# A mixture of experts after windowed attention: the first product in plain float32 on two row halves, without split operands, and the routing steps at other places

## The chip, the cores and the metric

The kernel runs on one core of one Trainium2 chip. Its engines are TensorE (PE in the profile; PEld is its weight load), VectorE (DVE), ScalarE (ACT), GpSimd (POOL) and the queue of SyncE (SP), which issues most transfers. Each follows its own list of instructions in order, and they meet at semaphores. The metric is the device time of one execution in microseconds; the profile's span runs from the first to the last instruction of one profiled execution.

## The reference, cut to what matters

Four sequences of 750 rows of 64 numbers go through three stages, each added to the last. First a windowed additive attention leaves 742 rows. Then comes a layer norm and a softmax attention over all 742 rows. Last is a dense mixture of eight experts, of which each row uses the two likeliest:

```python
logits = xf @ gate_w + gate_b                  # xf: 4*742 normalised rows x 64, gate_w 64 x 8
probs = jax.nn.softmax(logits, axis=-1)
top2_vals, top2_idx = jax.lax.top_k(probs, 2)
cw = zeros((N, 8)).at[arange(N)[:, None], top2_idx].add(top2_vals)
for w1, b1, w2, b2, we in zip(W1, B1, W2, B2, cw.T):     # W1 8 x 64 x 128, W2 8 x 128 x 64
    h = gelu(xf @ w1 + b1)
    out = out + we[:, None] * (h @ w2 + b2)
```

The kernel computes every expert for every row and multiplies by the weight, which is zero for six of the eight.

## The kernel before, in words

Each batch's 742 rows are padded to 756, six tiles of 126. The attention's score loop has 24 slots (`B * NT`, batch by batch). In slot n TensorE turns the softmax's output (`probs_up`, L1168), computes the scores of slot n + 2 (`split_mm`, L976), and for each group of three slots the product with the values (`values`, L1179) and the row product that adds its two halves (`values_rows`, L1189). VectorE adds the bias and takes the maximum (`scores`, L657), ScalarE takes the exponential (L916) and copies the turned tiles out (L924).

After a batch's attention its rows need a norm and a routing. These steps are the `post` functions, and four tables say where each engine does them: `PE_POST`, `ACT_POST`, `DVE_POST`, `POOL_POST`. A plain number there is a slot of the score loop (a half, such as 22.5, stands just before that slot's values), and `x(k)` is the place of expert product k. VectorE has 28 parts for each batch: 0 to 2 are sums, 3 to 7 moments (L545 to L557), 8 the normalisation (six instructions, L710), 9 and 10 the low part of the turned rows (L718), 11 to 27 the routing (logits with bias, two maxima, softmax, weights into `cws`, L758). TensorE's five steps are two triples of transposes (L1204), the logits, and two triples that turn the weights (L1219); all go through PSUM bank 7, and each waits until the one before has been read. GpSimd adds the attention to its input (L399 to L402) and takes powers (L405).

The first expert products take half a batch (378 columns) and one expert at a time: `up(k)`, k = 0 to 63, into banks 0 to 3 in turn. ScalarE applies the gelu (L966). `down(k)` is the second product (L1251), even and odd experts in the two column halves of banks 4 and 5, four at a time, six products behind. VectorE multiplies by the gates (`gated`, L784) and frees the bank; GpSimd adds over pairs of experts (L413); `y_rows` sums the halves (L1259) every eight experts. The gates of a batch go to memory and come back spread over 64 partitions (`gates`, queue of SP).

Operands in float32r lose low bits, so the kernel splits them. The first half of the partitions of `nS` holds the high part of a row, the second half the low part, and every weight has a high and a low matrix:

```python
split_mm(ps[:, k % 4, 0:HALF], [(w1_h[:, e, :], x), (w1_l[:, e, :], x)]).then_inc(up_mm, 1)
```

The weights are split by GpSimd (L353, L356) after it has taken the powers for the attention's norm (L363). VectorE then normalises batch 2 (`normalize`, L625), and behind that, in `first_splits`, adds the bias to batch 0's values (L599), which frees the bank that TensorE's next transposes need. A product in plain float32 is two instructions of TensorE in the trace, whether as `down`, `values` or the first stage's L984; one in float32r is one.

Of the kernel before, what the change touches and what calls it, by code (L numbers as in the profile page):

```python
# [37 lines left out]
GT = 3  # L38
# [22 lines left out]
def audio_tower(nc, xrow, xcol, w_qry, w_key, tok_v, tok_b, ln1_g, ln1_b, qkv_w, qkv_b, rtable, scale,  # L61
# [5 lines left out]
    with ExitStack() as ctx:  # L67
# [10 lines left out]
        def f32(t):  # L78

            return t.bitcast(F32)  # L80
# [58 lines left out]
        hS = sb("hS", [128, B, NP], F32R)  # L139
        kS = sb("kS", [128, B, NP], F32R)  # L140
# [19 lines left out]
        nS = hS  # L160
# [19 lines left out]
        prep_dve, prep_mm, prep_act, prep_pool = sem("prep_dve"), sem("prep_mm"), sem("prep_act"), sem("prep_pool")  # L180
# [21 lines left out]
        pool_chain, post_dve, nS_h, nS_l, lg_shift, lg_exp, cw_done, cw_h = (  # L202
            sem("pool_chain"), sem("post_dve"), sem("nS_h"), sem("nS_l"), sem("lg_shift"),
# [17 lines left out]
        def x(*slots):  # L221
# [15 lines left out]
        assert all(sum(p[0] == b for ps in DVE_POST.values() for p in ps) == 28 for b in range(B))  # L237

# [92 lines left out]
        def _(pool):  # L331
# [19 lines left out]
            def split(hi, lo, src, after=None):  # L351

                nc.gpsimd.tensor_copy(hi, src).then_inc(prep_pool, 1)  # L353
                n[0] += 1
                pool.wait_ge(prep_pool, n[0])
                return nc.gpsimd.tensor_tensor(lo, src, f32(hi), ALU.subtract)  # L356

            n = [0]
            pool.wait_ge(const_set, 1)
            for j in range(2):  # L360
# [954 lines left out]
```

## Time and profile before

| | |
|---|---|
| median of three runs | 253.75 us (253.53 to 254.94) |
| the profiled execution itself | 255.92 us |
| its span | 254.1 us |
| mean granted clock of TensorE | 0.889 of 2.4 GHz |
| TensorE busy with products | 203.5 us, 80% of the span |
| VectorE, ScalarE, GpSimd busy | 142.5, 131.9 and 59.7 us |

Products are pipelined and their ends are modelled, so a busy TensorE isn't one at its peak. In a timeline row the first number is the start, the second the time from the first instruction's start to the last one's end; the time that a row takes of its engine is the start of the next row less its own. What a row waited for stands in brackets, with the idle time before it.

### The profile page before, as it was taken

What the parts mean: (1) busy time and instruction counts of PE and PEld (TensorE: products, weight loads), DVE (VectorE), ACT (ScalarE), POOL (GpSimd) and SP (SyncE); (2) the same over time, 40 slices, a digit from 0 to 9 for tenths busy, and PEclk for the clock granted to TensorE, in tenths of its full rate; (3) what the DMA queues carried; (4) which work ended last, traced back from release to release, by engine and by line L of the source; (5) the groups of instructions that cost most, each with busy time, mean ns of one, the idle gap of its engine ahead of it and who ended that gap; (6) DMA issues with size and microseconds to landing.
All of it is one profiled execution on the core that took longest, in us unless ns stands there. A gap on an engine that the chain in (4) does not pass through costs nothing.

```text
span 254.1 us, 3566 instructions
## 1 busy us (share of the span) xinstructions
PE 203.5 (80%) x1192; PEld 141.7 (56%) x1192; DVE 142.5 (56%) x396; ACT 131.9 (52%) x248; POOL 59.7 (23%) x84
## 2 busy tenths in 40 slices
PE   6846969984689778999989728965979689799982
PEld 5422339974689655776756513552645347466641
DVE  3669664568747543456777680069647435744440
ACT  2373752356225477778766612265628446755530
POOL 3000000228700000024260160017231212333341
PEclk9998899999558999999999955697779589999996
DMA  4150580000000000000000000900380019216701
GB/s 133 17 126 12 115 123 0 3 0 1 3 0 0 0 0 3 0 1 3 1 0 4 0 0 16 224 11 0 82 166 0 3 34 196 50 36 137 136 0 30
DMA packets 16899, 10.58 MB, mean 42 GB/s; under 512 B 11188, under 2 KB 16500, under 8 KB 16882
## 3 DMA queue, kind: packets, MB, share of 16 engines
q1 hardware_dynamic: 16402, 10.34, 20.0%
q8 instruction: 9, 0.15, 0.3%
q10 hardware_dynamic: 480, 0.03, 0.1%
q14 instruction: 8, 0.07, 0.1%
HBM read 9.51 MB, written 0.86 MB: 41 GB/s over the span
## 4 chain that ended last, share of the span: by engine, by line
PE 54%; DVE 26%; issue 8%; ACT 7%; POOL 2%; DMA 1%; POOLq 0%; SPq 0%; DVEq 0%; ACTq 0%
PE ps L976 17%; PE ps L1251 8%; PE ps L1179 6%; PE ps L1168 6%; DVE ts L327 5%; PE ps L1219 2%; PE ps L1259 2%; PE ps L1072 2%; DVE n L625 2%; ACT pT L924 2%; DVE n L710 2%; PE ps L1075 2%; ACT ts L835 2%; PE ps L1189 2%; PE ps L1020 2%
## 5 line engine op out<-in xcount | busy, mean ns | idle before, releaser
L966 ACT ACTIVATE ts<-ps,b1s 128x378 f32<-128x378 f32 x64 | 33.4, 576 | 23.6 <-PE ps L976 23.5
L657 DVE CUSTOM_DVE_ANT_0 ts<-ps,hankel 126x742 f32<-126x742 f32 x24 | 22.2, 930 | 23.4 <-PE ps L976 23.3
L916 ACT ACTIVATE xT<-ts,nmax 126x742 f32<-126x742 f32 x24 | 22.0, 915 | 17.9 <-DVE nmax L657 17.8
L1251 PE MATMUL ps<-ts,w2s 128*64 128x378 f32 x128 | 27.9, 558 | 0.5 <-DVE kbuf L784 0.5
L976 PE MATMUL ps<-hS,w_h 128*128 128x378 f32 x64 | 26.4, 412 | 0.5 <-ACT ts L966 0.5
L1168 PE MATMUL ps<-ident,xT 126*126 126x126 f32 x144 | 20.3, 277 | 6.6 <-ACT pT L924 5.8
L1168 PEld LDWEIGHTS ps<-ident,xT 126*126 126x126 f32 x144 | 15.4, 141 | 14.7 <-ACT xT L916 10.1
L976 PE MATMUL ps<-kS,qk 128*126 128x372 f32 x96 | 22.0, 352 | 0.8 <-DVE vals L599 0.8
L976 PE MATMUL ps<-hS,w_l 128*128 128x378 f32 x64 | 22.5, 352 | 0.0
L1179 PE MATMUL ps<-pT,vals 126*64 126x378 f32 x96 | 21.8, 571 | 0.7 <-DVE qbuf L673 0.5
L924 ACT ACTIVATE pT<-ps 126x378 f32<-126x378 f32 x48 | 20.3, 474 | 0.8 <-PE ps L1168 0.8
L976 PEld LDWEIGHTS ps<-hS,w_h 128*128 128x128 f32 x64 | 13.0, 203 | 12.5 <-ACT ts L966 6.5
L1020 PE MATMUL ps<-ts,v 128*64 128x378 f32 x72 | 14.4, 539 | 6.5 <-ACT ts L835 6.5
L399 POOL TENSOR_TENSOR ln<-ln,half_neg 126x6 f32<-126x6 f32 x4 | 5.3, 1328 | 56.9 <-DVE ln L699 56.9
L835 ACT ACTIVATE ts<-ts 128x2295 f32<-128x2295 f32 (+1 forms) x8 | 13.1, 1638 | 7.1 <-DVE ts L327 6.9
L413 POOL TENSOR_TENSOR kbuf<-kbuf 128x378 f32<-128x378 f32 x12 | 10.8, 900 | 25.3 <-DVE kbuf L784 24.8
L363 POOL TENSOR_TENSOR ln<-ln,half_neg 126x12 f32<-126x12 f32 x2 | 4.6, 2278 | 51.7 <-DVE ln L557 51.7
L327 DVE TENSOR_TENSOR ts<-qbuf,kbuf 128x765 f32<-128x765 f32 x18 | 16.0, 946 | 0.5 <-ACT kbuf L823 0.5
L413 POOL TENSOR_TENSOR ts<-ts 128x378 f32<-128x378 f32 x12 | 10.8, 903 | 21.8 <-DVE ts L784 21.5
L976 PEld LDWEIGHTS ps<-kS,qk 128*126 128x126 f32 x96 | 15.4, 188 | 0.9 <-issue 0.9
L1251 PEld LDWEIGHTS ps<-ts,w2s 128*64 128x64 f32 x128 | 8.5, 151 | 11.7 <-issue 9.4
L1219 PE MATMUL ps<-ident,cws 126*72 126x126 f32 x24 | 6.0, 381 | 11.0 <-DVE cws L758 10.8
(175 smaller groups left out, 403.6 us busy)
## 6 DMA issues: line engine op xcount, KB each, us to landing
gb<-gate_rows SPq DMA_DIRECT2D x8, 378.0 KB, 6.2
qk<-gate_rows SPq DMA_DIRECT2D x8, 378.0 KB, 6.3
xT<-in_x_columns SPq DMA_DIRECT2D x2, 375.0 KB, 3.5
hankel<-table_ext SPq DMA_DIRECT2D x1, 675.3 KB
xr<-in_x SPq DMA_DIRECT2D x4, 157.5 KB
out<-h SPq DMA_DIRECT2D x4, 157.5 KB
w1s<-in_L_ffn_W SPq DMA_DIRECT2D x2, 256.0 KB
w2s<-in_L_ffn_W SPq DMA_DIRECT2D x1, 256.0 KB
```

Of the source, the lines that this page charges most:

```text
L327: return eng.tensor_tensor(ts[:, k % TS, r, :].rearrange("p (g i) -> p g i", i=WIN), q, key.to_broadcast([128, GROUPS, WIN]), ALU.add)
L413: ins = nc.gpsimd.tensor_tensor(yg[n % 2][:, 0, :], yg[n % 2][:, 0, :], yg[n % 2][:, q, :], ALU.add)
L657: nc.vector.tensor_tensor_reduce(out=sc[:, i % 2, :].rearrange("p (h m) -> p h m", h=2), in0=s, in1=bias, scale=-1.0, scalar=BIG, op0=ALU. ...
L835: nc.scalar.activation(t, t, ACT.Tanh).then_inc(tanh_w, 1)
L916: nc.scalar.activation(pr[:, i % 2, 0:NW], sc[:, i % 2, :], ACT.Exp, bias=nmax[:, i % 2:i % 2 + 1], scale=-1.0, accum_out=rsum[:, i:i + 1] ...
L924: nc.scalar.activation(pT[:, g % 2, 3 * h:3 * h + 3, t, :], ps[0:P, 4 + h, 0:HALF].rearrange("p (m n) -> p m n", n=P), ACT.Copy).then_inc( ...
L966: nc.scalar.activation(ge[:, k % RG, :], ps[:, k % 4, 0:HALF], ACT.Gelu, bias=b1s[:, k % E:k % E + 1]).then_inc(gelu_done, 1)
L976: ins = mm(o, a, b, start=start and n == 0, stop=stop and n == len(pairs) - 1)
L1020: ins = mm(ps[C * h:C * h + C, 2 * j, 0:HALF], v9[:, res, :], ts[:, k % TS, r, c0:c0 + HALF], start=res == 0, stop=res == WIN - 1)
L1168: ins = tp(ps[0:P, 4 + m // 3, P * (m % 3):P * (m % 3) + P], pr[:, i % 2, P * m:P * m + P], ident[0:P, 0:P])
L1179: ins = mm(ps[side:side + C, 6, 0:GT * P], vals[:, b, m, :], pT[:, g % 2, m, :, :].rearrange("p t n -> p (t n)"), start=(m < 2), stop=(m > ...
L1251: mm(ps[side:side + C, 4 + k // 2 % 2, 0:HALF], w2s[:, k % E, :], ge[:, k % RG, :], start=True, stop=True).then_inc(down_mm, 1)
```

## The change

The first expert product and the logits use the float32 rows and weights as they are. `nS` is a tensor of its own that holds the whole rows in both halves of the partitions; even experts read partitions 0 to 63, odd ones 64 to 127, each into its own bank. The split weights, the splits on GpSimd and the low parts on VectorE are gone, so that VectorE has 26 parts. Routing steps have other places, and the last group of the attention's values goes to bank 4 instead of waiting for bank 6.

```diff
-        gate_h, gate_l = sb("gate_h", [128, E], F32R), sb("gate_l", [128, E], F32R)
-        w1_h, w1_l = sb("w1_h", [128, E, H], F32R), sb("w1_l", [128, E, H], F32R)
+        nS = sb("nS", [128, B, NP])
-        nS = hS
-        PE_POST = by_slot((16, 18, 20, 22.5, 23), x(0, 1, 3, 7, 8), x(10, 11, 14, 21, 22), x(24, 25, 29, 36, 37))
-        ACT_POST = by_slot((17, 19, 21, 23, 23), x(1, 2, 4, 8, 9), x(11, 12, 16, 22, 23), x(25, 26, 31, 37, 38))
-        DVE_POST = by_slot((9,) * 3 + (13,) * 5 + (15, 17, 19) + (21,) * 8 + (22,) * 9,
-                           (15,) * 3 + (19,) * 5 + (21,) + x(0, 1) + x(3) * 3 + x(4) * 5 + x(5) * 5 + x(6) * 4,
-                           (21,) * 3 + x(2) * 5 + x(7, 11, 13) + x(15) * 3 + x(17) * 5 + x(18) * 5 + x(19) * 4,
-                           x(3) * 3 + x(12) * 5 + x(17, 26, 27) + x(30) * 3 + x(32) * 5 + x(33) * 5 + x(34) * 4)
-        POOL_POST = by_slot((9, 14), (15, 20), (21,) + x(2), x(3, 13))
+        PE_POST = by_slot((14, 14.5, 15.5, 18.5, 19.5), (20, 20.5, 21.5) + x(3, 5), x(7, 9, 11, 18, 20), x(22, 24, 27, 34, 36))
+        ACT_POST = by_slot((14, 15, 16, 19, 20), (20, 21, 22) + x(4, 6), x(8, 10, 13, 19, 21), x(23, 25, 29, 35, 37))
+        DVE_POST = by_slot((9,) * 3 + (11,) * 5 + (13,) + (16,) * 4 + (17,) * 6 + (18,) * 7,
+                           (15,) * 3 + (17,) * 5 + (19,) + (22,) * 4 + (23,) * 6 + x(0) * 7,
+                           (22,) * 3 + x(1) * 5 + x(4) + x(12) * 3 + x(13) * 5 + x(14) * 5 + x(15) * 4,
+                           x(5) * 3 + x(12) * 5 + x(16) + x(28) * 3 + x(29) * 5 + x(30) * 5 + x(31) * 4)
+        POOL_POST = by_slot((9, 12), (15, 18), (22,) + x(2), x(5, 13))
...
-                if j == 0:
-                    pool.wait_ge(ffnw_in, FFNW)
-                    split(gate_h[:, :], gate_l[:, :], gatew[:, :])
-            for half in (slice(0, E // 2), slice(E // 2, E)):
-                low = split(w1_h[:, half, :], w1_l[:, half, :], w1s[:, half, :])
-            low.then_inc(prep_pool, 1)
+            pool.wait_ge(ffnw_in, FFNW)
...
-                elif part < 11:
-                    h = part - 9
-                    dve.wait_ge(nS_h, 2 * b + h + 1)
-                    c = slice(HALF * h, HALF * h + HALF)
-                    nc.vector.tensor_tensor(nS[C:128, b, c], ps[C:128, 7, 0:HALF], f32(nS[C:128, b, c]),
-                                            ALU.subtract).then_inc(nS_l, 1)
...
-            attention_out(NG - 2)
-            attention_out(NG - 1)
             for k in range(KC + LAG + 2):
+                if k == 1:
+                    attention_out(NG - 2)
+                if k == 4:
+                    attention_out(NG - 1)
...
-                nc.scalar.activation(oT[:, :], ps[:, 6, 0:GT * P], ACT.Copy).then_inc(oT_ev, 1)
+                nc.scalar.activation(oT[:, :], ps[:, 4 if g == NG - 1 else 6, 0:GT * P], ACT.Copy).then_inc(oT_ev, 1)
...
+                if n == B * NT - 1:
+                    sums_out(NG - 2)
...
-            sums_out(NG - 2)
-            sums_out(NG - 1)
             for k in range(KC):
+                if k == 1:
+                    sums_out(NG - 1)
...
-                at_least(pe, o_read, g)
+                bank = 4 if g == NG - 1 else 6
+                if bank == 6:
+                    at_least(pe, o_read, g)
...
+                if g == NG - 1:
+                    pe.wait_ge(o_read, g)
...
-                        y = nS[:, b, P * i:P * i + P]
-                        ins = split_mm(ps[0:P, 7, E * i:E * i + E], [(y, gate_h[:, :]), (y, gate_l[:, :])])
+                        ins = mm(ps[0:P, 7, E * i:E * i + E], nS[0:C, b, P * i:P * i + P], gatew[0:C, :], start=True,
+                                 stop=True)
...
-                x = nS[:, b, HALF * hf:HALF * hf + HALF]
+                rows = slice(C * (e % 2), C * (e % 2) + C)
                 at_least(pe, gelu_done, k - 3)
-                split_mm(ps[:, k % 4, 0:HALF], [(w1_h[:, e, :], x), (w1_l[:, e, :], x)]).then_inc(up_mm, 1)
+                mm(ps[:, k % 4, 0:HALF], w1s[rows, e, :], nS[rows, b, HALF * hf:HALF * hf + HALF], start=True,
+                   stop=True).then_inc(up_mm, 1)
...
+            values(NG - 1, 0, 1, 2)
+            values_rows(NG - 2)
             pe.wait_ge(s_max, B * NT)
-            values_rows(NG - 2)
-            values(NG - 1, 0, 1, 2)
...
-                if k == 1:
+                if k == 3:
                     values_rows(NG - 1)
```

## Rows read from the trace of the kernel before

**Rows 1.** Windows: start and end, busy time per engine, granted clock, DMA.
```profile
core 0: us, PE busy (x) PEld busy (x) DVE busy (x) ACT busy (x) POOL busy (x), PEclk, DMA share, GB/s
56.00:61.60 5.60, 4.02 (x31) 3.81 (x29) 4.59 (x16) 3.31 (x5) 3.69 (x4) 1.00 0.00 0
61.60:65.60 4.00, 0.12 (x2) 0.04 (x1) 3.94 (x8) 2.15 (x6) 3.53 (x5) 0.89 0.01 2
65.60:78.50 12.90, 12.25 (x50) 12.12 (x50) 7.02 (x8) 4.54 (x6) 3.20 (x4) 0.50 0.01 1
...
163.30:223.60 60.30, 48.31 (x248) 30.47 (x246) 34.97 (x119) 35.67 (x62) 17.95 (x20) 0.86 0.31 64
223.60:243.60 20.00, 20.00 (x116) 12.92 (x114) 8.11 (x16) 12.18 (x24) 8.14 (x9) 1.00 0.48 98
```

**Rows 2.** Timeline from 50 to 85, all engines.
```profile
53.44 1.62 DVE L625 TENSOR_SCALAR n<-h,ln 126x128 f32<-126x128 f32 x6
...
60.27 0.61 POOL L353 CAST w_h<-w1s 128x512 fp32r<-128x512 f32 x1
...
60.36 4.42 DVE L625 TENSOR_SCALAR n<-h,ln 126x128 f32<-126x128 f32 x6 [0.84 <-POOL ln L365]
...
62.86 1.26 POOL L356 TENSOR_TENSOR w_l<-w1s,w_h 128x512 fp32r<-128x512 f32 x1
...
65.56 1.01 PE L1035 MATMUL ps<-wqk_h 128*128 128x256 f32 x3 [3.88 <-DVE vals L599]
...
83.98 1.60 PE L976 MATMUL ps<-kS,qk 128*126 128x372 f32 x8 [0.77 <-DVE vals L599]
```

**Rows 3.** Timeline of TensorE: first stage, then the steady expert stage.
```profile
10.86 1.43 PE L984 MATMUL ps<-xT,wk 128*128 128x378 f32 x4
...
227.29 0.44 PE L976 MATMUL ps<-hS,w_h 128*128 128x378 f32 x1
...
228.88 1.49 PE L1251 MATMUL ps<-ts,w2s 128*64 128x378 f32 x8
230.30 0.44 PE L976 MATMUL ps<-hS,w_h 128*128 128x378 f32 x1
...
230.75 0.77 PE L1259 MATMUL ps<-fold,ts 128*126 128x64 f32 x6
231.33 0.42 PE L976 MATMUL ps<-hS,w_h 128*128 128x378 f32 x1
...
232.55 1.49 PE L1251 MATMUL ps<-ts,w2s 128*64 128x378 f32 x8
```

**Rows 4.** Timeline of the score loop, slots 11 to 21.
```profile
112.92 0.83 PE L1168 MATMUL ps<-ident,xT 126*126 126x126 f32 x6 [0.18 <-ACT pT L924]
...
116.20 1.01 POOL L402 TENSOR_TENSOR xr<-qbuf,h 126x384 f32<-126x384 f32 x1
...
117.38 0.93 DVE L657 CUSTOM_DVE_ANT_0 ts<-ps,hankel 126x742 f32<-126x742 f32 x1 [1.23 <-PE ps L976]
...
120.25 0.84 PE L1168 MATMUL ps<-ident,xT 126*126 126x126 f32 x6 [0.17 <-ACT pT L924]
...
139.24 0.27 PE L976 MATMUL ps<-gate_h,hS 128*126 128x8 f32 x1
...
140.58 0.86 PE L1168 MATMUL ps<-ident,xT 126*126 126x126 f32 x6
```

**Rows 5.** Timeline from the last scores to the first expert product.
```profile
143.29 0.20 DVE L722 TENSOR_TENSOR pt<-ps,gateb 126x48 f32<-126x48 f32 x1
...
145.10 0.20 DVE L740 TENSOR_REDUCE pm<-pt 126x6 f32<-126x48 f32 x1
...
151.81 0.82 PE L1219 MATMUL ps<-ident,cws 126*72 126x126 f32 x3 [4.73 <-DVE cws L758]
152.56 2.79 PE L1179 MATMUL ps<-pT,vals 126*64 126x378 f32 x8
...
163.32 0.61 PE L976 MATMUL ps<-hS,w_h 128*128 128x378 f32 x1
```

**Rows 6.** Timeline of TensorE in the expert stage.
```profile
199.42 0.82 PE L1219 MATMUL ps<-ident,cws 126*72 126x126 f32 x3 [2.59 <-DVE cws L758]
```

More of the change, by code:

```diff
@@ L223, in x @@
             return tuple(S0 + n for n in slots)
-        PE_POST = by_slot((16, 18, 20, 22.5, 23), x(0, 1, 3, 7, 8), x(10, 11, 14, 21, 22), x(24, 25, 29, 36, 37))
-        ACT_POST = by_slot((17, 19, 21, 23, 23), x(1, 2, 4, 8, 9), x(11, 12, 16, 22, 23), x(25, 26, 31, 37, 38))
-        DVE_POST = by_slot((9,) * 3 + (13,) * 5 + (15, 17, 19) + (21,) * 8 + (22,) * 9,
-                           (15,) * 3 + (19,) * 5 + (21,) + x(0, 1) + x(3) * 3 + x(4) * 5 + x(5) * 5 + x(6) * 4,
-                           (21,) * 3 + x(2) * 5 + x(7, 11, 13) + x(15) * 3 + x(17) * 5 + x(18) * 5 + x(19) * 4,
-                           x(3) * 3 + x(12) * 5 + x(17, 26, 27) + x(30) * 3 + x(32) * 5 + x(33) * 5 + x(34) * 4)
-        POOL_POST = by_slot((9, 14), (15, 20), (21,) + x(2), x(3, 13))
-        assert all(sum(p[0] == b for ps in DVE_POST.values() for p in ps) == 28 for b in range(B))
+        PE_POST = by_slot((14, 14.5, 15.5, 18.5, 19.5), (20, 20.5, 21.5) + x(3, 5), x(7, 9, 11, 18, 20), x(22, 24, 27, 34, 36))
[5 more added lines that the diff above has]
+        POOL_POST = by_slot((9, 12), (15, 18), (22,) + x(2), x(5, 13))
+        assert all(sum(p[0] == b for ps in DVE_POST.values() for p in ps) == 26 for b in range(B))
         def halves(bank, rows=128):
@@ L350, in _ @@
             nc.gpsimd.memset(half_neg[:, :], -0.5).then_inc(const_set, 1)
[L351 to L358, printed above, removed]
             pool.wait_ge(const_set, 1)
@@ L713, in post @@
                     ins.then_inc(n3_done, 1)
[L714 to L720 removed]
+                elif part == 9:
                     dve.wait_ge(lg_mm, b + 1)
@@ L732, in post @@
                                                         op1=ALU.mult))
-                elif part in (15, 21):
+                elif part in (13, 19):
                     link(nc.vector.tensor_reduce(first, eq, AX.X, ALU.max))
+                elif part == 14:
+                    link(nc.vector.tensor_tensor(s1, eq, wide(first), ALU.is_equal))
+                elif part == 15:
+                    link(nc.vector.scalar_tensor_tensor(out=l2, in0=s1, scalar=-BIG, in1=lg, op0=ALU.mult, op1=ALU.add))
                 elif part == 16:
-                    link(nc.vector.tensor_tensor(s1, eq, wide(first), ALU.is_equal))
+                    link(nc.vector.tensor_reduce(second, l2, AX.X, ALU.max))
                 elif part == 17:
-                    link(nc.vector.scalar_tensor_tensor(out=l2, in0=s1, scalar=-BIG, in1=lg, op0=ALU.mult, op1=ALU.add))
+                    link(nc.vector.tensor_tensor(eq, l2, wide(second), ALU.is_equal))
                 elif part == 18:
-                    link(nc.vector.tensor_reduce(second, l2, AX.X, ALU.max))
-                elif part == 19:
-                    link(nc.vector.tensor_tensor(eq, l2, wide(second), ALU.is_equal))
+                    link(nc.vector.tensor_tensor(eq, eq, rk, ALU.mult))
                 elif part == 20:
-                    link(nc.vector.tensor_tensor(eq, eq, rk, ALU.mult))
+                    link(nc.vector.tensor_tensor(s2, eq, wide(first), ALU.is_equal))
+                elif part == 21:
+                    link(nc.vector.tensor_tensor(s1, s1, s2, ALU.add))
                 elif part == 22:
-                    link(nc.vector.tensor_tensor(s2, eq, wide(first), ALU.is_equal))
-                elif part == 23:
-                    link(nc.vector.tensor_tensor(s1, s1, s2, ALU.add))
-                elif part == 24:
                     dve.wait_ge(lg_exp, b + 1)
                     link(nc.vector.tensor_reduce(total, ex, AX.X, ALU.add))
-                elif part == 25:
+                elif part == 23:
                     link(nc.vector.reciprocal(total, total))
-                elif part == 26:
+                elif part == 24:
                     link(nc.vector.tensor_tensor(ex, ex, wide(total), ALU.mult))
```

25 lines of the change are left out of this document (12 added, 13 removed).

## The prediction, made before the changed kernel was run

> **What bounds the kernel now.** I read the stages in order of time: first busy time and granted clock per stage, then the timeline of each engine where a stage is slow. The reader is to see three losses, none of them in the product that gives the change its name. In the stage of windows after the attention rows are normalised, TensorE does 0.12 us of work in 4.0 us, and for the next 12.9 us it is granted 0.50, the lower of its two levels (1.2 GHz), although it is busy 12.25 of them [rows 1]. What came before is a normalisation on VectorE that takes 4.42 us, where the same six instructions took 1.62 us [rows 2]: GpSimd runs its splits of the expert weights from 60.27 to 64.12 beside it. TensorE waits 3.88 us for what VectorE does next [rows 2]. Second, after the last scores, TensorE waits 4.73 us for the routing weights of batch 0 and then works at half clock; the first expert product comes at 163.32 [rows 5]. Third, in the 60.3 us from there to product 39 TensorE is busy 48.3 at a mean clock of 0.86, with waits such as the 2.59 us for batch 2's routing weights [rows 1, 6]. Only the last 20.0 us before the tail are plain TensorE at full clock [rows 1].
>
> **The expert product itself.** A product was two float32r instructions. A run of four takes 1.59 us (227.29 to 228.88), of three 1.22, of one 0.45; the run of four followed by four second products (1.42), one product, the row sums (0.58), a run of three and again 1.42 makes 6.68 us for eight experts [rows 3]. Plain float32 costs more: two products over the whole array take 1.43 us, 0.71 each [rows 3]. But the second products are plain float32 too, alternate between two halves of the array's columns, and four of them fit in 1.42, 0.355 each: two at a time [rows 3]. The new first product alternates between two halves of the rows. No row shows halves of rows side by side, so its bounds are 0.355 (as column halves) and 0.71 (as full array). I take a slot of 0.71 for a neighbouring even and odd pair, since the column halves are the nearest thing: also float32, also 64 wide, also other banks.
> Pairs need neighbours, though. The order of the ups is broken by second products, row sums and routing steps: after product 14 come second products, product 15 alone, row sums, 16 to 18, second products, 19 to 22. A run of one or two costs one slot, of three or four two. In the steady part that is five slots for eight experts, 3.55 us against 0.45 + 1.22 + 1.59 = 3.26: 0.29 more. Three rounds (products 40 to 63) add 0.9 us. So the edit that names the change loses a little here.
> The run of four less the run of three is 0.37 per product, so 0.11 of a run is turning from one shape of the array to another [rows 3]. The Trainium skill (TensorEngine Tiling (Array Packing), Key Properties) says that changing the tiling mode drains the engine, which speaks against this change: ups now have another shape than routing steps and row sums. Fifteen such steps before product 39, two turns each at the row's 0.11, are 3.3 us; the sum would be that much higher if my allowance for losses below didn't hold them.
>
> **The splits removed.** GpSimd keeps one scaling of a small tile in place of 3.85 us of splits there (60.27 to 64.12). Normalisation then takes 1.62 instead of 4.42: 2.8 us less, from 60.36 on, on the chain to the first scores at 83.98 [rows 2]. TensorE's idle time falls from 3.88 to about 1.1, and between 56 and 61.6 it kept 1.00 while idle for 1.6 of 5.6 us [rows 1]. If the clock holds, the 12.9 us stage shrinks to no less than VectorE's 7.02 busy in it: up to 5.9 more. Bounds 2.8 and 8.7; I take 7.0, as the hand-overs between engines keep the stage above VectorE's sum. The split of the gate's weights goes at no gain, and the wait for the weights' DMA, now before the scaling, costs nothing: the splits at 60.27 stood behind the same wait and did not idle [rows 2]. The low part of the rows (eight instructions on VectorE) goes too, and with it a step between the two triples of transposes.
>
> **Routing moved into the score loop.** Undisturbed, three slots take 7.33 us (112.92 to 120.25) [rows 4]. Ten slots from 14 on end at 144.7. TensorE's added steps there are six triples of transposes (an estimate of 0.4 each, as six with the scores behind them fill a third of a slot) and two sets of logits, 1.34 each (139.24 to 140.58) [rows 4]; the new logits are again twelve instructions of 8 columns. That is 5.1: 149.8. The last group's values, no longer waiting for bank 6, are twelve instructions at the rate of the second products, 2.1; the row product 0.6: 152.5. Now what waits. VectorE's moments of batch 0 move from slot 13 to 11, behind GpSimd's sum that ends at 117.21; the scores reduction queued behind them ran at 117.38; with the moments ahead of it (taken as long as a normalisation, the nearest row, 1.62) it comes some 1.5 us later, and the softmax behind it: about 1.0 on TensorE [rows 4]. In slots 16 to 19 VectorE has four reductions of 0.93 [rows 4], 17 routing parts at 0.26 (143.29 to 145.10 is seven) [rows 5], batch 1's moments and its normalisation at 1.62 each: 11.3 us, as much as TensorE's 11.5 (four slots, logits, a triple), but unevenly spread; I take 2.0. ScalarE stands in slot 20 before TensorE's triple for batch 1, with the next softmax behind it: 1.0. First product at 156.5, 6.8 earlier. Bounds of the stalls: 1.0 (only the first) and 8.0 (every routing part of batch 0 and the normalisation on the path), so 9.8 to none less than 2.8.
> On SP's queue the gates of batches 0 and 1 are written earlier by as much; their reads wait for nothing new, and those of batch 2 still wait for the first output, 15 products ahead of use.
>
> **From product 0 to 39.** Work after: 26 slots (five long runs, sixteen short) 18.5; nine sets of second products 12.8; three row sums 1.7; ten triples, two logits and a row product 7.3: 40.3. Before, the same reckoning gives 39.8 (15.9 + 12.8 + 1.7 + 9.4), so of 60.3 us 20.5 were waits and half clock. After, batch 1's routing is done on arrival, its two table changes on ScalarE are gone, and batch 2's and 3's weights are asked for three slots after VectorE's last part instead of two, with no low parts ahead of the logits. What is late next is VectorE at products 12 to 16: seventeen routing parts, batch 3's moments and its normalisation stand between the gated sums that free the two banks of the second products. I keep half the loss, 10.3 (bounds 4 and 20.5): 50.6, or 9.7 less.
>
> **Sum.** 254.1 - 7.0 - 6.8 - 9.7 + 0.9 = 231.5 of span, with the tail of 10.5 as it was. The median stands 0.35 below that span (the profiled execution itself took 255.92): 231.1, say 231.
>
> **Rivals.** (1) Row halves don't run side by side. For: the trace never shows it. Against: column halves do. 64 products at 0.71 instead of 42 slots: 22 x 0.71 = 15.6, so 246.7.
> (2) The clock falls in the projection stage anyway. For: what remains in the gap is transposes and short fillers, and the row at 0.50 was busy 95% [rows 1]; against: the row at 1.00 with 28% idle. Only 2.8 of 7.0 is gained: 235. The Trainium skill (TensorE: Matmul & The Clock Gate, Part 4: PE-mode transpose) says that transposes don't count as busy for the clock; by that this rival comes true, and no row here parts transposes from the rest.
> (3) The waits only move: VectorE's routing binds in the new places as in the old, and products 0 to 39 lose 20.5 as now: 241.
> (4) Slower: products on half the rows let the clock down through the whole expert stage. Eight instructions take 2.79 us at 1.2 GHz [rows 5] for 1.49 at 2.4 [rows 3], so 61 us of work there could grow by up to 56: 287. It decides once some 0.4 of that stage runs at half clock over what I count. For: the stage already has a mean of 0.86. Against: column halves held 1.00 for 20 us [rows 1].
>
> **How the numbers follow.** Forecast 0.55 (own range 224 to 239), rivals 0.13, 0.15, 0.11 and 0.04, and 0.02 for (1) and (3) together, which ends about where the kernel is. A difference under 0.5% (1.3 us) can't be told from none. Forecast and rivals (1) to (3) are all faster: 0.94, of which I leave 0.02 for mishaps. Faster 0.92, same 0.03, slower 0.05. The range takes in rivals (1) to (3) above and, below, stalls and losses nearer their low bounds: 223 to 247.
>
> **What would show it.** The normalisation's second six at about 1.7 us, first scores near 77 and a clock of 1.00 before them; first expert product near 149.5 on the new axis (156.5 less 7.0); pairs of float32 instructions of the ups starting together; eight experts in about 7.0 us at the end; ScalarE without table changes for batch 1. The prediction is wrong if ups start one behind the other, if scores slow from slot 11 on by more than 8 us, or if the granted clock falls in the expert stage.

## The result, and the profile after

The changed kernel takes 237.43 us in the median (233.7 to 238.68) against 253.75 for the kernel before; the ratio is 0.927, 95% interval 0.914 to 0.939. A second set of six runs gave 235.73 (231.67 to 238.9) against 253.93, ratio 0.924 (0.917 to 0.931). Some executions of a kernel took over 1.5% longer than its fastest one; medians and ranges are over all runs, the ratios leave these out. The forecast was 231 with a range of 223 to 247.

The profiled execution took 238.68 us, its span 236.0. Its first stage, whose code the change leaves alone, ended 4.4 us later than before; a second profile of the same kernel (first experiment) has that start as before and a span of 231.9. Because of this the stages are compared each from its own start. The windows of the profile after, cut at the first normalisation, the first scores, the first expert product, product 39 and product 63 (the columns are those of [rows 1]):

```profile
core 0: us, PE busy (x) PEld busy (x) DVE busy (x) ACT busy (x) POOL busy (x), PEclk, DMA share, GB/s
0.00:57.82 57.82, 46.26 (x277) 30.01 (x278) 32.30 (x80) 23.94 (x33) 4.57 (x23) 0.91 0.28 58
57.82:82.00 24.18, 19.18 (x128) 17.72 (x127) 19.61 (x49) 13.33 (x21) 6.79 (x7) 0.93 0.00 1
68.00:72.00 4.00, 4.00 (x20) 3.94 (x18) 2.10 (x3) 2.70 (x4) 3.71 (x4) 0.57 0.02 4
82.00:157.22 75.22, 66.71 (x427) 47.79 (x427) 44.26 (x143) 48.70 (x112) 15.57 (x16) 0.95 0.11 22
157.22:203.44 46.22, 43.07 (x230) 20.32 (x229) 26.33 (x98) 30.20 (x56) 17.95 (x20) 1.00 0.36 73
203.44:225.66 22.22, 22.22 (x117) 10.08 (x115) 8.12 (x16) 12.16 (x24) 8.08 (x9) 1.00 0.43 89
```

The reader is to see that the stretch at the low clock in the projection stage is down from 12.9 us [rows 1] to some 3.4 (inside 68 to 72), and that the expert stage, at a mean of 0.86 before, is now granted 1.00 from its first product to product 63. TensorE idles 3.2 of 46.2 us there; before it was 12.0 of 60.3.

The timeline of the changed kernel, in order of time: the projection stage, the score loop with its end, the waits of the expert stage, and eight experts of its steady part:

```profile
57.82 1.62 DVE L610 TENSOR_SCALAR n<-h,ln 126x128 f32<-126x128 f32 x6
...
64.74 1.65 DVE L610 TENSOR_SCALAR n<-h,ln 126x128 f32<-126x128 f32 x6 [0.84 <-POOL ln L355]
64.79 0.41 POOL L357 TENSOR_SCALAR g2b<-g2b 126x64 f32<-126x64 f32 x1
...
67.16 0.62 PE L1018 MATMUL ps<-wqk_h 128*128 128x256 f32 x3 [1.12 <-DVE vals L584]
...
115.37 0.86 DVE L530 BATCH_NORM_STATS2 st<-xr 126x6 f32<-126x64 f32 x6 [1.90 <-POOL xr L387]
...
118.60 0.86 PE L1164 MATMUL ps<-pT,vals 126*64 126x378 f32 x4 [1.26 <-DVE qbuf L658]
...
120.11 0.84 PE L1151 MATMUL ps<-ident,xT 126*126 126x126 f32 x6 [0.66 <-ACT pT L905]
...
138.53 0.49 PE L1206 MATMUL ps<-ident,cws 126*72 126x126 f32 x3 [2.28 <-DVE cws L737]
...
152.51 3.98 PE L1164 MATMUL ps<-pT,vals 126*64 126x378 f32 x20
...
157.22 1.54 PE L1231 MATMUL ps<-nS,w1s 64*128 64x378 f32 x8
...
173.50 0.86 PE L1239 MATMUL ps<-ts,w2s 128*64 128x378 f32 x4 [1.17 <-DVE ts L762]
...
179.99 0.86 PE L1239 MATMUL ps<-ts,w2s 128*64 128x378 f32 x4 [0.97 <-DVE kbuf L762]
...
205.07 1.53 PE L1231 MATMUL ps<-nS,w1s 64*128 64x378 f32 x6
206.53 1.49 PE L1239 MATMUL ps<-ts,w2s 128*64 128x378 f32 x8
207.95 1.54 PE L1231 MATMUL ps<-nS,w1s 64*128 64x378 f32 x8
209.42 1.49 PE L1239 MATMUL ps<-ts,w2s 128*64 128x378 f32 x8
210.84 0.90 PE L1231 MATMUL ps<-nS,w1s 64*128 64x378 f32 x2
211.67 0.87 PE L1247 MATMUL ps<-fold,ts 128*126 128x64 f32 x6
212.47 1.53 PE L1231 MATMUL ps<-nS,w1s 64*128 64x378 f32 x6
```

Normalising batch 2 takes 1.65 us beside a scaling of 0.41 us on GpSimd, where it took 4.42 beside the splits [rows 2], and TensorE waits 1.12 us there for 3.88. The wait for batch 0's routing weights is 2.28 us inside the loop; it was 4.73 behind it [rows 5]. A run of four first products takes 1.47 us from its start to the next group's (207.95 to 209.42), one of three 1.46, one alone 0.83, the row sums 0.80; before, 1.59, 1.22, 0.45 and 0.58 [rows 3]. So eight experts take 7.40 us (205.07 to 212.47) for 6.68.

### The profile page after: what moved, and what is told of

Read it like the earlier page. It is cut to its first block, busy times and chain, and to the rows that moved or that the text cites. A ratio compares the mean times of both kernels' runs of the same rounds, so it can differ in the third digit from the quotient of the medians.

```text
span 236.0 us, 3542 instructions
## 1 busy us (share of the span) xinstructions
PE 201.7 (85%) x1192; PEld 128.1 (54%) x1192; DVE 133.1 (56%) x388; ACT 128.9 (55%) x246; POOL 55.7 (24%) x78
## 4 chain that ended last, share of the span: by engine, by line
PE 60%; DVE 19%; ACT 7%; issue 7%; POOL 4%; DMA 2%; POOLq 0%; SPq 0%; ACTq 0%; DVEq 0%
PE ps L1231 11%; PE ps L1239 8%; PE ps L959 7%; PE ps L1164 6%; PE ps L1151 5%; PE ps L1003 4%; DVE ts L325 4%; PE ps L1247 2%; PE ps L1055 2%; PE ps L967 2%; PE ps L1199 2%; PE ps L1058 2%; ACT ts L816 2%; DVE st L530 2%; PE ps L1176 2%
## 5 line engine op out<-in xcount | busy, mean ns | idle before, releaser
L1231 PE MATMUL ps<-nS,w1s 64*128 64x378 f32 x128 | 35.6, 518 | 0.0
L897 ACT ACTIVATE xT<-ts,nmax 126x742 f32<-126x742 f32 x24 | 22.0, 915 | 15.3 <-DVE nmax L642 15.1
L1239 PE MATMUL ps<-ts,w2s 128*64 128x378 f32 x128 | 24.5, 495 | 2.4 <-DVE kbuf L762 1.2
L1151 PE MATMUL ps<-ident,xT 126*126 126x126 f32 x144 | 21.2, 286 | 4.6 <-ACT pT L905 3.8
L1151 PEld LDWEIGHTS ps<-ident,xT 126*126 126x126 f32 x144 | 16.1, 145 | 13.0 <-ACT xT L897 6.9
L1003 PE MATMUL ps<-ts,v 128*64 128x378 f32 x72 | 17.1, 624 | 6.9 <-ACT ts L816 6.9
L1231 PEld LDWEIGHTS ps<-nS,w1s 64*128 64x128 f32 x128 | 14.0, 185 | 13.4 <-ACT ts L949 5.8
L1164 PE MATMUL ps<-pT,vals 126*64 126x378 f32 x96 | 19.6, 523 | 1.3 <-DVE qbuf L658 1.3
L1239 PEld LDWEIGHTS ps<-ts,w2s 128*64 128x64 f32 x128 | 7.6, 135 | 15.9 <-issue 14.2
L398 POOL TENSOR_TENSOR ts<-ts 128x378 f32<-128x378 f32 x12 | 10.8, 903 | 18.8 <-DVE ts L762 18.4
L398 POOL TENSOR_TENSOR kbuf<-kbuf 128x378 f32<-128x378 f32 x12 | 10.8, 897 | 18.4 <-DVE kbuf L762 17.5
L1003 PEld LDWEIGHTS ps<-ts,v 128*64 128x64 f32 x72 | 5.8, 163 | 14.9 <-issue 9.6
L1164 PEld LDWEIGHTS ps<-pT,vals 126*64 126x64 f32 x96 | 5.9, 144 | 8.5 <-issue 8.0
```

The lines of the kernel that those rows point to most:

```text
L398: ins = nc.gpsimd.tensor_tensor(yg[n % 2][:, 0, :], yg[n % 2][:, 0, :], yg[n % 2][:, q, :], ALU.add)
L897: nc.scalar.activation(pr[:, i % 2, 0:NW], sc[:, i % 2, :], ACT.Exp, bias=nmax[:, i % 2:i % 2 + 1], scale=-1.0, accum_out=rsum[:, i:i + 1] ...
L1003: ins = mm(ps[C * h:C * h + C, 2 * j, 0:HALF], v9[:, res, :], ts[:, k % TS, r, c0:c0 + HALF], start=res == 0, stop=res == WIN - 1)
L1151: ins = tp(ps[0:P, 4 + m // 3, P * (m % 3):P * (m % 3) + P], pr[:, i % 2, P * m:P * m + P], ident[0:P, 0:P])
L1164: ins = mm(ps[side:side + C, bank, 0:GT * P], vals[:, b, m, :], pT[:, g % 2, m, :, :].rearrange("p t n -> p (t n)"), start=(m < 2), stop=( ...
L1231: mm(ps[:, k % 4, 0:HALF], w1s[rows, e, :], nS[rows, b, HALF * hf:HALF * hf + HALF], start=True, stop=True).then_inc(up_mm, 1)
```

## The experiments

The table says how long each stretch took in each kernel's profile. The stretches are cut at the first normalisation, the first scores, the first expert product and product 40, and end with the span. The last two columns are the median of the timed runs and the ratio to the kernel before, which ran beside each set; kernels of different sets are compared by the ratio. Each kernel from "one row half" on is the changed kernel with that edit, except "places alone", which is the kernel before with part of the change.

| kernel | first normalisation at | to first scores | to first product | to product 40 | to the end | median us | ratio |
|---|---|---|---|---|---|---|---|
| before | 53.44 | 30.54 | 79.34 | 61.34 | 29.4 | 253.5 to 254.5 in four sets | 1 |
| before, again | 54.45 | 30.66 | 79.36 | 61.42 | 29.4 | 258.8 (two runs) | 1.018 |
| changed | 57.82 | 24.18 | 75.22 | 47.85 | 30.9 | 237.43 | 0.927 |
| changed, again | 53.62 | 24.15 | 75.19 | 47.97 | 31.0 | 235.73 | 0.924 |
| one row half | 57.92 | 24.19 | 73.61 | 54.84 | 37.3 | 252.03 | 0.987 |
| splits back | 58.23 | 27.87 | 75.22 | 47.84 | 30.9 | 238.92 | 0.933 |
| old places | 56.20 | 24.18 | 75.71 | 63.22 | 31.0 | 252.24 | 0.98, of one run |
| old handover | 58.72 | 22.98 | 75.13 | 49.60 | 31.0 | 239.59 | 0.929 |
| loop places | 58.05 | 24.19 | 71.54 | 48.75 | 31.4 | 236.93 | 0.933 |
| early warm | 54.97 | 24.12 | 73.63 | 47.97 | 30.9 | 233.62 | 0.921 |
| seven behind | 53.58 | 22.98 | 73.62 | 61.13 | 29.8 | 244.49 | 0.962 |
| seven behind, moved along | 54.55 | 22.96 | 73.64 | 48.56 | 29.1 | 230.87 | 0.909 |
| both | 53.53 | 24.16 | 75.21 | 48.48 | 28.5 | 231.57 | 0.907 |
| places alone | 54.57 | 26.84 | 74.21 | 51.20 | 28.9 | 238.86 | 0.940 |

**The changed kernel again.** No edit.

> The changed kernel once more. In its first profile the stretch up to the first normalisation, in whose code nothing was changed, ended 4.4 us later than before (57.8 against 53.4 us), beside a granted clock of 0.71 to 0.86 from 16 to 40 us. Theory: that is the clock of one execution; another profile shows another pattern there, with the first normalisation anywhere from 53 to 58 us, and the times spread over 233 to 239 us as the first four did. Rival: something in the change makes the start slow every time; then the first normalisation comes at 57 to 58 us again and the times stay near 237.5.

The first normalisation came at 53.62 us. The windows of the first stage show why, first the changed kernel's first profile, then its second:

```profile
16.00:40.00 24.00, 17.57 (x89) 7.25 (x90) 16.75 (x29) 12.44 (x11) 0.00 (x0) 0.79 0.42 83
```

```profile
16.00:40.00 24.00, 18.24 (x119) 8.84 (x116) 15.41 (x28) 13.27 (x14) 0.00 (x0) 0.93 0.44 80
```

The same code got 0.79 once and 0.93 once, and the two profiles differ by 4.2 us here. So the late start belongs to the execution and not to the change, and the times spread from 231.67 to 238.9, about as the theory said.

**One row half.** All first products on the same rows:

```diff
-                rows = slice(C * (e % 2), C * (e % 2) + C)
+                rows = slice(0, C)
```

> All 64 first products read rows 0 to 63 of the weights and of the normalised rows, so no two are in different row groups (the numbers stay the same, since both halves hold the same). Theory: even and odd experts run side by side, and this takes it away: the eight experts of the steady part go from 7.40 to about 8.9 us (two runs of four or three at 2.85 and 2.14 in place of 1.47 and 1.46, the single one unchanged), and the kernel is 10 to 15 us slower, about 248 to 252. Rival: the pairs only look as if they ran side by side, because the ends of matmuls are modelled; then nothing changes, 234 to 239.

The kernel took 252.03 us (247.82 to 264.58), ratio to before 0.987 (0.980 to 0.993): 16.3 us over the changed kernel's 235.73. From the first product on its profile is 13.2 us longer than the changed kernel's second. Its timeline, a run of three and a run of four:

```profile
210.56 2.17 PE L1231 MATMUL ps<-nS,w1s 64*128 64x378 f32 x6
...
214.08 2.80 PE L1231 MATMUL ps<-nS,w1s 64*128 64x378 f32 x8
```

A run of four now takes 2.73 us (214.08 to 216.81 in the same timeline, against 1.47). The rival fell: pairs do run side by side, and that is worth 0.63 us for each.

**Splits back.** GpSimd's four splits, written into `nS`, which isn't in use yet:

```diff
             pool.wait_ge(ffnw_in, FFNW)
+            parts = nS.ap().rearrange("p b n -> p (b n)")[:, 0:2 * E * H].rearrange("p (s e h) -> p s e h", s=2, e=E)
+            for n, half in enumerate((slice(0, E // 2), slice(E // 2, E))):
+                hi, lo = parts[:, 0, half, :].bitcast(F32R), parts[:, 1, half, :].bitcast(F32R)
+                nc.gpsimd.tensor_copy(hi, w1s[:, half, :]).then_inc(prep_pool, 1)
+                pool.wait_ge(prep_pool, n + 1)
+                nc.gpsimd.tensor_tensor(lo, w1s[:, half, :], f32(hi), ALU.subtract)
```

> GpSimd's four splits of the first weights are put back at their old place, ahead of the scaling of the second norm's gain; nothing reads what they write. Theory: normalise(2) is slowed beside them from 1.65 to about 4.4 us, TensorE then idles nearly 4 us in that place and is granted the lower clock for most of the projection stage: 6 to 7 us slower, 242 to 245. Rival: the low clock of that stage has other causes (transposes in the gap) and comes or stays away by itself; then only the 2.8 us of the normalisation come back, 237 to 241.

238.92 us (235.46 to 242.93), 3.2 over the changed kernel in the same set. The ratios, 0.933 (0.928 to 0.938) and 0.924 (0.917 to 0.931), are 2.3 us apart and their intervals overlap; in the profile's stretch it is 3.7. The timeline and a window of it:

```profile
65.14 4.42 DVE L616 TENSOR_SCALAR n<-h,ln 126x128 f32<-126x128 f32 x6 [0.84 <-POOL ln L355]
...
70.34 1.00 PE L1024 MATMUL ps<-wqk_h 128*128 128x256 f32 x3 [3.88 <-DVE vals L590]
```

```profile
69.00:76.00 7.00, 5.66 (x24) 5.67 (x24) 4.22 (x7) 2.53 (x3) 4.28 (x5) 0.51 0.01 2
```

The normalisation and the wait of 3.88 us are back to the hundredth, but the low clock lasts about 6.8 us, not 12.9. The theory's 6 to 7 fell; the rival's 2.8 plus some 0.9 for the clock is what the splits cost in this profile.

**Old places.** The four tables as before (without the low parts), and the last copy of sums one place earlier:

```diff
-        PE_POST = by_slot((14, 14.5, 15.5, 18.5, 19.5), (20, 20.5, 21.5) + x(3, 5), x(7, 9, 11, 18, 20), x(22, 24, 27, 34, 36))
+        PE_POST = by_slot((16, 18, 20, 22.5, 23), x(0, 1, 3, 7, 8), x(10, 11, 14, 21, 22), x(24, 25, 29, 36, 37))
...
-                if k == 4:
+                if k == 3:
                     attention_out(NG - 1)
```

> The routing steps of all four engines go back to the places of the kernel before (without the low parts, which no longer exist); the float32 products, the missing splits and the new handover of the last groups stay. Theory: the places are worth most of the gain between the first scores and product 39, since batches 0 and 1 are routed inside the score loop: 10 to 14 us slower, 247 to 251, with a wait of 4 to 5 us for the routing weights of batch 0 behind the score loop. Rival: the waits only change their place, and the gain there comes from the clock that plain float32 products hold: 0 to 4 us slower, 237 to 241.

252.24 us (247.93 to 253.4), 16.5 more than the changed kernel, and as much between the fastest runs of the two (247.93 and 231.67). The rival fell. The theory's 10 to 14 us were a little low, and the place was another: from the first scores to the first product the stretch grew by 0.5 us only, and all the rest, 15.3 us, came between products 0 and 40. With the old places the last scores came 57.3 us after the first, with the new ones 65.0, and the part from there to the first product was shorter by about as much (18.4 for 10.2, from the timelines). The timeline has the wait for batch 0's routing weights behind the loop as before; the window is that of products 0 to 40:

```profile
148.31 0.82 PE L1206 MATMUL ps<-ident,cws 126*72 126x126 f32 x3 [4.88 <-DVE cws L737]
```

```profile
156.09:219.31 63.22, 56.23 (x255) 26.87 (x254) 32.10 (x114) 35.11 (x62) 17.93 (x20) 0.89 0.38 76
```

**Old handover.** The last group's values back in bank 6, both copies ahead of the first product:

```diff
-                bank = 4 if g == NG - 1 else 6
-                if bank == 6:
-                    at_least(pe, o_read, g)
+                at_least(pe, o_read, g)
...
-                if k == 1:
-                    attention_out(NG - 2)
-                if k == 4:
-                    attention_out(NG - 1)
```

> The end of the score loop as in the kernel before: the last group's values go to bank 6, behind the read of the group before, and ScalarE and VectorE copy both groups out ahead of the first expert product. All else as changed. Theory: since the routing places alone left the stretch from first scores to first product at 75.7 us, the 4.1 us gained there come from this handover: the stretch goes from 75.2 to 78 to 80 us, with 2 to 4 us back in TensorE's wait at its end. Rival: the handover is worth under 1 us, and the gain came from the removed low parts and the logits in plain float32.

The theory's 78 to 80 us didn't come: the stretch took 75.13, like the changed kernel's 75.19. But its mean clock was 0.98 and not 0.95, and at 0.98 the loop with the new handover takes 73.6 (one row half, early warm, both tries at seven behind). So at like clock the old handover costs 1.5 us, more than the rival's 1. Products 0 to 40 took 1.6 us more. The ratio (0.929, 0.926 to 0.933; median 239.59) doesn't part it from the changed kernel clearly.

```profile
81.70:156.83 75.13, 65.35 (x426) 47.15 (x426) 41.58 (x137) 47.37 (x111) 15.60 (x16) 0.98 0.11 22
```

**Places alone.** The kernel before, with the new tables and the new handover (the low parts of batches 0 to 3 in VectorE's places 14 and 15, 20 and 21, x(9, 11), x(24, 26)).

> The kernel before with only the routing steps at the new places and the new handover of the last groups; the float32r products of split weights, the splits on GpSimd and the low parts of the rows stay (the low parts in the slot in which ScalarE copies the high ones). Theory: with the old places back, the changed kernel lost 15.8 us of its gain of 22.4, and with the splits back 3.7; so the places alone bring 13 to 16 us, 238 to 241, and the float32 product itself is worth nothing or costs 1 to 3 us. Rival: the places pay only together with the shorter routing (no low parts, logits in plain float32), since VectorE is what binds in the score loop; then the stretch from first scores to first product is longer than 79 us and the time 244 to 250.

238.86 us (237.47 to 241.66), ratio 0.940 (0.936 to 0.945): 15.5 us under the kernel before, with float32r products and splits. The theory held; the rival fell, with 74.21 us in its stretch. Windows to the first scores with the low stretch inside it, of products 0 to 40, and of products 40 to 63:

```profile
54.57:81.41 26.84, 19.07 (x128) 17.67 (x127) 22.38 (x49) 13.19 (x21) 10.41 (x11) 0.94 0.00 1
66.50:70.00 3.50, 3.32 (x14) 3.32 (x15) 2.32 (x4) 0.80 (x1) 3.42 (x4) 0.51 0.02 5
...
155.62:206.82 51.20, 45.71 (x239) 29.58 (x238) 30.36 (x106) 30.90 (x57) 19.63 (x22) 0.87 0.31 66
206.82:225.80 18.98, 18.98 (x108) 11.89 (x108) 8.00 (x15) 11.80 (x24) 8.13 (x9) 1.00 0.51 104
```

Against the second profile of the changed kernel it loses 2.7 us up to the first scores, where the splits are, and 3.2 in products 0 to 40, and wins 1.0 in the score loop and 2.1 behind product 40. The 3.2 in products 0 to 40 go with a wait for the low part of batch 2's rows and with the lower clock around it, as its timeline and a window show:

```profile
166.09 0.89 PE L1212 MATMUL ps<-ident,n 126*128 126x126 f32 x3 [1.60 <-DVE hS L718]
```

```profile
165.50:179.20 13.70, 13.11 (x44) 8.16 (x45) 6.62 (x29) 6.06 (x9) 7.32 (x9) 0.50 0.38 73
```

So plain float32 saves the splits and the low parts, and the product that names the change loses 2.1 us behind product 40. The two kernels' ratios, 0.940 and 0.924, are 4.2 us apart; with the 2.3 us of the splits set aside they leave under 2 us, which these runs can't tell apart from zero. No run parts the product from the low parts.

**Seven behind.** A forecast from the runs' own prices: second products one place later, so that no first product stands alone.

```diff
-LAG, TURN = 6, 4
+LAG, TURN = 7, 4
```

> The second products follow one place later (seven products behind the first ones in place of six), so that the row sums fall right behind a group of second products and the first products of the steady part come in two runs of four, in place of runs of four, one and three. Theory: what eight experts cost is set by the number of runs of row-half products and of turns between tile shapes: a run of four takes 1.47 us, one of three 1.46, one alone 0.83, so eight experts go from 7.41 to about 6.6 us; three such rounds after product 40 give 2.4 us, and with part of it before, the kernel is 3 to 6 us faster than the changed one. Rival: the one place more that the second products wait, or the row sums that now stand right behind them, make TensorE wait for VectorE's gated sums or GpSimd's additions; then eight experts stay at 7.3 to 7.5 us or more, and the time is the same or up to 2 us longer.

Each was right in one place. The timeline of the steady part has eight experts in 6.59 us (211.31 to 217.90 in it), as the theory said. But products 0 to 40 took 61.13 us with the rival's wait, and the time, 244.49 us (ratio 0.962, 0.956 to 0.967), is outside both forecasts. The first row below is a wait for the gated sums; the window is what followed it:

```profile
171.47 1.53 PE L1239 MATMUL ps<-ts,w2s 128*64 128x378 f32 x4 [2.47 <-DVE ts L762]
```

```profile
172.00:192.10 20.10, 20.10 (x58) 8.10 (x54) 4.68 (x13) 5.78 (x12) 2.95 (x4) 0.52 0.00 1
```

A wait of 2.47 us was followed by 20.1 us at the lower level.

**Seven behind, moved along.** VectorE's gated sums at the same place against the second products as in the changed kernel, and each place after the score loop one later:

```diff
-                if k >= LAG and k % 2 == 0 and k < KC + LAG:
+                if k >= LAG and (k - LAG) % 2 == 0 and k < KC + LAG:
```

> The second products seven places behind the first ones, as once before, but VectorE's gated sums and all routing steps behind the score loop moved one place later with them, so that each stands to the second products as in the changed kernel. Theory: the 11.6 us by which products 0 to 39 grew in the first try came from the gated sums, which stood one place later against the second products (waits of 2.47 and 1.27 us for them, then the lower clock); with them moved, products 0 to 39 take 46 to 48 us and the rounds of eight 6.6 us as in that try: 2 to 5 us faster than the changed kernel. Rival: the longer distance itself lets TensorE wait (ScalarE's eight buffers, or the row sums right behind the second products); then products 0 to 39 take over 52 us again.

230.87 us (229.49 to 231.89), ratio 0.909 (0.905 to 0.914): faster than both kernels, 4.9 us under the changed one's 235.73 by medians and 3.7 by the ratios. Products 0 to 40 take 48.56 us, a little over the theory's 46 to 48 and far from the rival's 52. Waits of 1.59 us for gated sums and 1.08 for GpSimd stayed there, with a short stretch at the lower clock behind them (a mean of 0.96). The two waits:

```profile
169.13 0.86 PE L1239 MATMUL ps<-ts,w2s 128*64 128x378 f32 x4 [1.59 <-DVE ts L762]
...
171.07 0.87 PE L1247 MATMUL ps<-fold,ts 128*126 128x64 f32 x6 [1.08 <-POOL ts L398]
```

A round of its steady part:

```profile
199.71 1.54 PE L1231 MATMUL ps<-nS,w1s 64*128 64x378 f32 x8
201.18 1.49 PE L1239 MATMUL ps<-ts,w2s 128*64 128x378 f32 x8
...
205.49 0.87 PE L1247 MATMUL ps<-fold,ts 128*126 128x64 f32 x6
206.29 1.54 PE L1231 MATMUL ps<-nS,w1s 64*128 64x378 f32 x8
```

6.58 us for eight experts, 0.1 less than float32r took [rows 3]. Its projection stage had no low stretch and its score loop a clock of 0.98 (22.96 and 73.64), as some kernels had that don't touch the second products; these 2.7 us can't be put down to the edit. Its own stretches give 1.9 us less behind product 40 and 0.6 more ahead of it, 1.3 in all; the rest of the 3.1 us between the two spans is clock in earlier stages.

**Loop places.** VectorE's moments of batch 0 a slot later, the transposes of batch 0's weights half a slot later:

```diff
-        PE_POST = by_slot((14, 14.5, 15.5, 18.5, 19.5), (20, 20.5, 21.5) + x(3, 5), x(7, 9, 11, 18, 20), x(22, 24, 27, 34, 36))
+        PE_POST = by_slot((14, 14.5, 15.5, 19, 20), (20.5, 21, 22) + x(3, 5), x(7, 9, 11, 18, 20), x(22, 24, 27, 34, 36))
...
-        DVE_POST = by_slot((9,) * 3 + (11,) * 5 + (13,) + (16,) * 4 + (17,) * 6 + (18,) * 7,
+        DVE_POST = by_slot((9,) * 3 + (12,) * 5 + (13,) + (16,) * 4 + (17,) * 6 + (18,) * 7,
```

> Two places in the score loop: VectorE's moments of batch 0 go from slot 11 to slot 12, and TensorE's transposes of batch 0's routing weights go half a slot later (with those of batch 1's rows behind them). Theory: the moments wait 1.9 us for GpSimd in slot 11 with the score reduction queued behind them, and TensorE waits 2.28 us for the routing weights in slot 18 to 19 and then runs on at the lower clock; both go, and the stretch from the first scores to the first product falls from 75.2 to 71 to 73 us. Rival: in slots 16 to 19 VectorE's work as a whole binds, so the wait moves to the next thing that VectorE delivers: 74 to 76 us for the same stretch, and the same time.

The stretch fell to 71.54 us at a clock of 1.00, and the wait for the weights to 0.68:

```profile
137.70 0.49 PE L1206 MATMUL ps<-ident,cws 126*72 126x126 f32 x3 [0.68 <-DVE cws L737]
```

The times don't bear it out: 236.93 (234.8 to 243.83), ratio 0.933 (0.929 to 0.937), no better than the changed kernel. Part of the profile's 3.6 us is the clock that the same loop had in other kernels too (73.6). The rest may be hidden by the first stage: the profiled execution, of 236.68 us, had the late start (58.05 against 53.62). No run settles it.

**Early warm.** 27 products of the identity in four waits of the first stage, such as

```diff
             keys_queries(1)
+            early_warm(10)
```

> Extra products of the identity into a free bank in four waits of TensorE in the first stage (10 behind the keys and queries, 8, 3 and 6 behind the following groups of window products), so that the engine is busy while it waits for ScalarE. Theory: the 4.4 us by which two profiles of the changed kernel differ (first normalisation at 53.6 or 57.8 us) are the granted clock in this stage; if it holds at 1.00 with the fillers, the first normalisation comes at 52 to 54 us in each run, and the spread of the times falls from 7 us to under 3. Rival: the low stretches come whatever TensorE does, and then the fillers cost up to 3 us at the lower clock: 56 to 60 us.

The clock held, as the window from 16 to 40 us shows; the first normalisation came at 54.97, a little outside the theory's bounds, since the fillers themselves take time. The times were 233.62 (231.95 to 235.97), ratio 0.921 (0.917 to 0.924), which isn't clear of the changed kernel's 0.924. Their spread of 4.0 us is over the theory's 3; it was 7.2 in the changed kernel, but 4.2 and 2.4 in two kernels without fillers (places alone; seven behind, moved along), so that the narrowing isn't shown.

```profile
16.00:40.00 24.00, 20.46 (x143) 11.59 (x144) 16.75 (x30) 13.46 (x15) 0.00 (x0) 1.00 0.44 79
```

**Both.** Fillers and seven behind, moved along, in one kernel.

> Second products seven places behind with everything moved along, and the fillers in the first stage, in one kernel. Theory: the two act in different stages and add up: 2 us from the fillers by the medians (235.7 to 233.6) on top of 230.9 gives 228.5 to 229.5, with a spread under 4 us. Rival: the run with the distance of seven had no slow start in its six times (229.5 to 231.9), so the fillers have nothing to remove there and cost what they take when the clock is low: 230.5 to 232.

231.57 us (229.44 to 233.78), ratio 0.907 (0.902 to 0.913). The time is in the rival's range and over the theory's. Beside 0.909 for seven behind alone, what the fillers add is too small to see in six runs.

**Before, again.** No edit.

> The kernel before once more, for its projection stage. From the first normalisation to the first scores its first profile took 30.5 us, with 12.9 us at a granted clock of 0.50; the same code took 26.8 us beside the new routing places, with some 4 us at the low clock. Theory: the long stretch at the low clock was a matter of that one execution, and the prediction, which set 5.9 us of gain against it, was made on a row that doesn't recur: 26 to 28.5 us here. Rival: the kernel before does this every time, and it is the other kernels' places that shorten it: 30 to 31 us again.

The theory fell. The stretch took 30.66 us, with the long low clock:

```profile
66.00:79.50 13.50, 12.28 (x49) 12.15 (x50) 7.59 (x9) 4.53 (x6) 3.82 (x4) 0.50 0.01 1
```

## Why the prediction came out as it did

**The sum** was 231.5 of span. The second profile, whose start is that of before within 0.2 us, has 231.9. The first has 236.0, and the medians, 237.43 and 235.73 us, are 6.4 and 4.7 over the forecast's 231: it had no term for the first stage's clock. On the second profile's axis the first scores come at 77.77 (77 was forecast) and the first product at 152.96 (149.5). Behind the good sum all four terms were off: two gains were 0.6 and 2.7 us smaller than forecast and a cost 1.3 larger, and against these one gain was 4.4 larger. That they cancel is luck.

**Projection stage, −7.0.** Measured −6.4 (30.54 to 24.15), and the mechanism is shown by putting the splits back: 4.42 against 1.65 us, 3.88 of wait against 1.12. Two things were off. The clock didn't hold; a low stretch of 3.4 us stayed, worth 1.2 (24.15 against 22.96 in a kernel that had none there). And the splits account for 2.7 to 3.7 of the 6.4 (26.84 and 27.87 against 24.15). The rest is the low clock's length: at least 12.9 and 13.5 us in two executions of the kernel before, some 6.8 and 3.4 in two other kernels with the same splits of the expert weights (splits back, places alone), all four behind the same wait of 3.88. What sets it was not found. Rival (2), with 2.8 gained, had the price of the splits right and was wrong on what was gained. The Trainium skill's rule behind it (TensorE: Matmul & The Clock Gate, Part 4: PE-mode transpose), that transposes don't count as busy, is neither borne out nor refuted: behind the changed kernel's gap, with idle time and transposes, a low stretch came in seven profiles (24.12 to 24.19 us for the stage) and stayed away in three (22.96 to 22.98), and no run parted the transposes from the idle time beside them.

**Score loop and handover, −6.8.** Measured −4.1. The stalls were foreseen in place and size: 1.26 and 0.66 at the moments of batch 0 (I took 1.0), 2.28 behind VectorE's slots 16 to 19 (2.0), no stall of 1.0 in slot 20: 4.2 for 4.0. What the step left out is the clock after a stall: the stretch had 0.95, and four kernels with the same loop and 0.98 (those named at the old handover) took 73.6 in place of 75.2. The other 1.1 was not traced to one place. The old places alone left the stretch about as it was: the routing that moved in made the loop longer by as much as the part behind it became shorter. The old handover alone cost 1.5 us at like clock. So this term's gain was seen, and not traced to one of the two.

**Products 0 to 39, −9.7.** Measured 60.3 to 46.2, −14.1. This is where the new places pay: 15.3 us to product 40 when they are undone. Of the 20.5 us of loss before, 12.0 were idle time and 8.5 the clock (48.3 busy for the 39.8 of work reckoned) [rows 1]. I kept half, 10.3; what stayed is 3.2 of idle time and nothing of the clock. Against that, the work was 43.1 and not the 40.3 that I reckoned: at the prices of the steady part, below, sixteen short slots and three row sums alone are 2.6 dearer. The prediction had named 3.3 us of turns there and left them to its allowance. VectorE is late about where it was forecast, behind products 14 and 18: waits of 1.17 and 0.97 us for gated sums. That shorter waits are why the clock held is argued and not shown: with waits of up to 1.2 us TensorE kept 1.00, with 1.59 and 1.08 (seven behind, moved along) it had 0.96, and with one of 2.47 (seven behind) 0.52 for 20 us. Rival (3), that the waits only move, is what the first try at seven behind did, and not this change. Rival (4), a clock that falls, came out the other way round.

**Steady part, +0.9.** Measured 0.72 per round of eight, where 0.29 was forecast, so +2.2 for three. That the product named in the title loses a little was right, and the slot of 0.71 per pair too (a run of four 1.47; on one row half 2.73), so rival (1) fell. The size fell short on the turns: one product alone 0.83, not 0.71, and the row sums 0.80, not 0.58. Taking out one run of a single product brought a round from 7.40 to 6.58 us. The Trainium skill (TensorEngine Tiling (Array Packing), Key Properties) says that changing the tiling mode drains the engine; the trace shows the longer steps at such turns and not the drain itself.

**What the parts are worth** by medians: places and handover alone 15.5 of the 18.2 us gained in the sets of six, the splits 3.2, the product about nothing. By the ratios it is 6.0 of 7.6 points, about four fifths, and 0.9 for the splits.

## What to carry to other kernels

When a change bundles a new instruction with a new order of work, price the order first: here it was about four fifths of the gain, and the instruction in the title brought none that could be measured. A wait costs itself and often some time at the lower clock after it, so a step of a placement table is judged by both, and in more than one execution. In this kernel products on row halves beat split float32r only where their runs were even and unbroken, 6.58 against 6.68 us for eight experts; line the other groups up with them, and move everything that feeds these groups along.

## What the runs showed of the hardware

Two float32 products on different row halves run side by side although each is two instructions: 128 instructions of 518 ns mean took 35.6 us of TensorE in the changed kernel and, with all on one half, 48.8. It isn't bound to like products: the logits, on rows 0 to 63, started 0.01 us behind a first product of an odd expert and ran beside it, as the changed kernel's timeline shows:

```profile
168.68 0.58 PE L1231 MATMUL ps<-nS,w1s 64*128 64x378 f32 x1
168.69 0.60 PE L1199 MATMUL ps<-gatew,nS 64*126 64x8 f32 x4
```

And how long the low clock lasts doesn't follow from the wait ahead of it: 3.88 us were followed by at least 12.9 us of it in the kernel before, by 6.8 with the splits put back and by some 3.4 in places alone, 2.47 us by 20. Nor does a busy TensorE end it at once: in these 20.1 us it was busy throughout.
